# Sums over nine patches and over attended tokens: trees of row additions in place of strided reductions

### What does this kernel compute?

```python
# tokenizer: hw windows of N = 9 patches, H8 = 8 heads of 32
attn = jax.nn.softmax(jnp.einsum('bhnd,bhnkd->bhnk', q * scale, k_), axis=-1)
agg  = jnp.einsum('bhnk,bhnkd->bhnd', attn, v_)          # sum over the nine patches
local_out = red + agg @ la_proj_w + la_proj_b
...
# layers 0 and 1: T = 5 tokens, 16 heads of 16, causal
att = jax.nn.softmax(att, axis=-1)
y   = jnp.einsum('bhqk,bhkd->bhqd', att, v)              # sum over the attended tokens
```

### What was edited?

Each strided reduction over rows becomes additions of whole rows: pairs of halves, then what is left. The intermediate sums go back into the rows of prod or aprod. "link" makes an instruction of VectorE wait for the one before it by a semaphore. Row NPATCH of prod, in which the second group kept the sum of its first six rows, is no longer written. For t = 0 a copy takes the place of the reduction over one row.

```diff
             def window_values_first():
-                ve.tensor_reduce(agg[:, :], prod[:, 0:NPATCH, :].rearrange("p t f -> p f t"), AX.X, ALU.add
-                                 ).then_inc(agg_ready, 1)
+                link(ve.tensor_tensor(prod[:, 0:4, :], prod[:, 0:4, :], prod[:, 4:8, :], ALU.add))
+                link(ve.tensor_tensor(prod[:, 0:2, :], prod[:, 0:2, :], prod[:, 2:4, :], ALU.add))
+                link(ve.tensor_tensor(prod[:, 0, :], prod[:, 0, :], prod[:, 1, :], ALU.add))
+                ve.tensor_tensor(agg[:, :], prod[:, 0, :], prod[:, 8, :], ALU.add).then_inc(agg_ready, 1)
                 ve.wait_ge(agg_ready, 1)
 
             def window_values_second():
...
                 weigh(0, 3)
                 ve.wait_ge(ev["kv"], 2 * NPATCH + 6)
                 link(weigh(3, 6))
-                link(ve.tensor_reduce(prod[:, NPATCH, :], prod[:, 0:6, :].rearrange("p t f -> p f t"), AX.X, ALU.add))
+                link(ve.tensor_tensor(prod[:, 0:3, :], prod[:, 0:3, :], prod[:, 3:6, :], ALU.add))
                 ve.wait_ge(ev["kv"], 3 * NPATCH)
                 link(weigh(6, NPATCH))
                 ve.wait_ge(pe_step["aggT"], 1)
-                ve.tensor_reduce(agg[:, :], prod[:, 6:NPATCH + 1, :].rearrange("p t f -> p f t"), AX.X, ALU.add
-                                 ).then_inc(agg_ready, 1)
+                link(ve.tensor_tensor(prod[:, 0:3, :], prod[:, 0:3, :], prod[:, 6:NPATCH, :], ALU.add))
+                link(ve.tensor_tensor(prod[:, 0, :], prod[:, 0, :], prod[:, 1, :], ALU.add))
+                ve.tensor_tensor(agg[:, :], prod[:, 0, :], prod[:, 2, :], ALU.add).then_inc(agg_ready, 1)
...
                 link(ve.tensor_tensor(aprod[:, 0:t + 1, :].rearrange("p s (h d) -> p s h d", d=HD), v, pr, ALU.mult))
-                ve.tensor_reduce(y[:, t, :], aprod[:, 0:t + 1, :].rearrange("p s f -> p f s"), AX.X, ALU.add
-                                 ).then_inc(y_ready, 1)
+                if t == 0:
+                    last = ve.tensor_copy(y[:, 0, :], aprod[:, 0, :])
+                else:
+                    if t == 3:
+                        link(ve.tensor_tensor(aprod[:, 0:2, :], aprod[:, 0:2, :], aprod[:, 2:4, :], ALU.add))
+                    if t == 2:
+                        link(ve.tensor_tensor(aprod[:, 0, :], aprod[:, 0, :], aprod[:, 2, :], ALU.add))
+                    last = ve.tensor_tensor(y[:, t, :], aprod[:, 0, :], aprod[:, 1, :], ALU.add)
+                last.then_inc(y_ready, 1)
                 ve.wait_ge(y_ready, T * layer + t + 1)
```

### Where does the old version spend its time?

How to read it: one execution, slowest core, us unless ns; L and a number is a source line. 1 busy time by engine, 2 the same in 40 slices (tenths; PEclk the granted TensorE clock), 3 DMA queues, 4 the chain that set the end, 5 groups by cost and what they waited for, 6 DMA issues and landing times.

```text
span 228.1 us, 2959 instructions
## 1 busy us (share of the span) xinstructions
PE 200.3 (88%) x983; PEld 143.6 (63%) x983; DVE 151.8 (67%) x383; ACT 85.3 (37%) x192; POOL 63.2 (28%) x115
## 2 busy tenths in 40 slices
PE   6999999999995998839998799999989894996764
PEld 6678875566784887624487578767655583593332
DVE  0123452844799668883598648835698899898893
ACT  2012156735632764312343325353513201234671
POOL 1066752430415512002000300418511341153100
PEclk9999999999997999995999999999999997699999
DMA  6999999980006970000000000000000000000001
GB/s 151 211 207 257 261 227 242 351 355 13 4 0 237 427 302 3 0 0 0 3 1 0 0 0 3 0 0 1 3 1 0 0 3 0 0 0 0 0 24 37
DMA packets 8634, 18.95 MB, mean 83 GB/s; under 512 B 787, under 2 KB 6291, under 8 KB 7851
## 3 DMA queue, kind: packets, MB, share of 16 engines
q1 hardware_dynamic: 8619, 18.77, 28.9%
HBM read 18.44 MB, written 0.33 MB: 82 GB/s over the span
## 4 chain that ended last, share of the span: by engine, by line
PE 45%; DVE 27%; DMA 8%; ACT 7%; SPq 6%; issue 4%; POOL 2%; DVEq 0%; POOLq 0%; ACTq 0%
PE bank L348 40%; DMA at0p_sb<-in_at0p 8%; PE bank L359 4%; DVE prod L1240 2%; DVE kvb L1362 2%; DVE S L1364 2%; DVE agg L1245 2%; SPq L306 2%; DVE sc L1224 2%; DVE prod L1222 2%; SPq L319 1%; DVE prod L1255 1%; ACT kvb L798 1%; DVE kvb L1389 1%; SPq L316 1%
## 5 line engine op out<-in xcount | busy, mean ns | idle before, releaser
L348 PE MATMUL bank<-cw_sb,x_sb 120*128 120x256 f32 x180 | 42.9, 394 | 1.1 <-DMA cw_sb<-in_cw 0.7
L348 PEld LDWEIGHTS bank<-cw_sb,x_sb 120*128 120x128 f32 x180 | 35.0, 198 | 8.7 <-issue 2.4
L348 PE MATMUL bank<-tw,lnT 128*128 128x256 f32 (+1 forms) x108 | 35.2, 462 | 0.9 <-ACT kvb L798 0.6
L1090 POOL TENSOR_SCALAR veps<-mv 128x1 f32<-128x1 f32 (+1 forms) x35 | 10.3, 294 | 91.4 <-DVE mv L1177 91.1
L798 ACT ACTIVATE kvb<-bank 128x256 f32<-128x256 f32 (+3 forms) x43 | 19.2, 448 | 32.3 <-PE bank L348 25.4
L1176 DVE BATCH_NORM_STATS2 stats<-pe 128x6 f32<-128x256 f32 x18 | 7.6, 425 | 34.8 <-ACT pe L798 34.7
L354 PE MATMUL bank<-ones 128*128 128x128 f32 x162 | 23.2, 303 | 4.3 <-DVE S L1376 2.6
L354 PEld LDWEIGHTS bank<-ones 128*128 128x128 f32 x162 | 21.7, 214 | 6.3 <-DVE S L1376 2.8
L798 ACT ACTIVATE pe<-bank 128x256 f32<-128x256 f32 (+1 forms) x27 | 10.0, 370 | 38.6 <-PE bank L348 34.1
L348 PEld LDWEIGHTS bank<-tw,lnT 128*128 128x128 f32 x108 | 19.5, 195 | 7.5 <-issue 5.3
L1091 POOL TENSOR_TENSOR rstd<-veps,nhalf 128x1 f32<-128x1 f32 (+1 forms) x35 | 22.0, 628 | 2.9
(11 more groups left out here) (207 smaller groups left out, 304.0 us busy)
## 6 DMA issues: line engine op xcount, KB each, us to landing
x_sb<-in_xk SPq DMA_DIRECT2D x5, 900.0 KB, 17.7
gu_sb<-in_moe_gu SPq DMA_DIRECT2D x2, 1024.0 KB, 17.1
x_sb<-in_moe_d SPq DMA_DIRECT2D x1, 1280.0 KB, 5.8
tw<-in_tokw SPq DMA_DIRECT2D x2, 512.0 KB, 18.8
tw<-in_tokw SPq DMA_DIRECT2D x1, 1024.0 KB, 24.8
x_sb<-in_ffg SPq DMA_DIRECT2D x1, 1024.0 KB, 7.9
x_sb<-in_ffu SPq DMA_DIRECT2D x1, 1024.0 KB, 9.9
x_sb<-in_ffd SPq DMA_DIRECT2D x1, 1024.0 KB, 12.0
```

Of the source, the lines that this page charges most:

```text
L348: return te.matmul(o, l, r, start=(c == 0), stop=(c == n - 1))
L1090: link(po.tensor_scalar(veps[0:r, i:i + 1], mv[0:r, i, 1:2], EPS, None, ALU.add))
```

### How fast was the old version?

| what | us |
|---|---|
| median of three (lowest to highest) | 229.37 (228.79 to 230.7) |
| span of the profiled execution | 228.1 |
| TensorE matmul busy | 200.3 (88%) |
| VectorE busy, 383 instructions | 151.8 (67%) |
| ScalarE busy; GpSimd busy | 85.3; 63.2 |
| chain that ended last, by engine | PE 45%, DVE 27%, DMA 8%, ACT 7% |
| one VectorE TENSOR_TENSOR, fp32, 128 x 256; x 512; x 768 | 0.416; 0.682; 0.954 |
| layer 0 on the chain: L1388 products, t = 0 to 3 | 0.30, 0.43, 0.57, 0.70 |
| layer 0 on the chain: L1389 sums, t = 0 to 3 | 0.30, 0.43, 0.60, 1.04 |

### What was predicted before the run?

The prediction took a serial hand-over to bound the kernel around both window sums: VectorE makes agg while TensorE waits to transpose it. Gains of 1.2, 1.25 and 0.4 us (2.85), plus 0.3 for the clock, gave 226.2 us, range 224.4 to 228.0.

### Did it help?

The kernel now needs 1.5% less time.

The changed kernel took 225.65 us (median of four, 225.49 to 226.26) against 229.08 us for the kernel before (median of four, 227.1 to 230.7): a ratio of 0.985, 95% interval 0.980 to 0.990. Twelve later executions of it had a median of 224.72 us against 228.75 (17 executions of the kernel before on the same chip), ratio 0.990 (0.985 to 0.995). Every ratio leaves out executions more than 1.5% above the fastest of their kernel, so it need not be the quotient of the medians beside it; the comparisons by clock further down use all executions.

The account below looks back on a forecast made before the run.

Parts of the forecast that it names:

- the likeliest case: Whole kernel: faster by over 1%, chance 0.70; within 1% had 0.26, slower by over 1% 0.04.
- The second sum: Second window sum: additions end near 98.3 instead of 99.56 us, the last values being evicted late; 1.25 us gained, not 1.9.
- The attention values: Copy and additions replacing the attention-value reductions: about 0.4 us gained in the first layer, nothing counted in the second.
- The first sum: First window sum: four additions with hand-overs take 2.85 us against 4.07 for the reduction; 1.2 us gained.
- a way to no gain: VectorE's chained additions cost more beside GpSimd's than isolated rows say, or TensorE's low clock falls on more work: 229.9 us.
- The clock: Around 68 to 74 and 102 to 108 us: shorter TensorE idle stretches may spare some low clock; 0.3 us.
- first term: Gain counted for the first window sum, from the start of the sum to agg's transposition: 1.2 us.
- clock term: Gain counted for less time at TensorE's low granted clock: 0.3 us.

### Why was the prediction right?

The forecast was 226.2 us (224.4 to 228.0), faster by over 1% as the likeliest case; measured were 225.65 us against 229.08, ratio 0.985 (0.980 to 0.990). Twelve later executions put the ratio at 0.990 (0.985 to 0.995), on the edge of that case.

**Main cause: less VectorE work in three places on the path.** In the profiled executions the first window sum, from its start to the transposition of agg, went from 4.12 to 3.73 us; the stretch from the second window's scores to its transposition from 17.73 to 16.53; and the stretch from the class attention's sum to the next matmul in the first layer, which holds the attention values, from 7.29 to 6.84: 2.04 us, or 2.2 with another 0.15 behind the first transposition. Over all executions (42 before, 16 after) the mean fell by 3.7 us, from 228.96 to 225.28. A straight line of time against mean granted clock, through the 42 executions before, rises by 0.99 us for each 0.01 of clock that is missing; the changed kernel lies 2.7 us under it, and the twelve later executions lie 2.4 us under a line through the 17 of the kernel before that were measured on the same chip. The 0.2 to 0.5 us above 2.2 are not accounted for. That the work counts by itself, and not only the clock, was shown by giving TensorE unused matmuls in both waits: with the reductions that kernel took 227.29 us, with the additions 223.92 (on another chip, at a mean clock 0.008 higher, worth 0.8 us by the line).

**The second sum was right, and why it gains 1.2 and not 1.9 us.** The prediction held that its first addition saves 1.9 us but that 0.6 of it is lost again waiting for the last third of the values, and put the gain at 1.25 us. The trace after shows the wait, 0.71 us on the last eviction, and the gain, 1.20. With this sum alone changed the stretch was 16.54 us, the same, and the kernel took 227.45 us against 228.62; at equal clock it was 1.7 us under the kernel before. In every profile the stretch is 17.7 us with reductions and 16.5 with additions.

**The attention values were right.** About 0.4 us in the first layer was forecast, 0.45 came. For the second layer nothing was counted, and from that matmul to an activation of the feed-forward layer (at 208.50 us before, 202.34 after) nothing is gained: 84.07 us before, 84.11 after, with a stretch of 6.8 us at half the clock in both.

**The first sum was mis-sized, and its path was another: 1.2 us forecast, 0.39 found up to the transposition and 0.54 on the path.** The prices of the four additions, 1.22, 0.68, 0.42 and 0.42 us, came from rows in which VectorE worked alone. In place the first two cost that, and the last two 0.83 us each, since GpSimd added two patches into red at the same moment. The prediction named this only as a way to no gain. With GpSimd's additions held until agg was done, both took 0.43 us and the stretch up to the transposition 2.92 us, so the neighbour was the cause; one of the two ran beside loads at 333 GB/s, so the loads were not. It goes both ways: GpSimd's power instruction took 1.40 us beside the first addition, 0.57 beside the reduction before. The Trainium skill, page "SBUF — State Buffer", section "Who interferes with whom", says that a VectorE instruction with two inputs in SBUF contends with a GpSimd instruction that reads SBUF, and that tensor_reduce on this chip never does. The traces agree: 0.83 us for an addition beside GpSimd's, 0.43 without, while two patch additions of GpSimd took 1.59 us beside the reduction and 1.78 beside the additions.

The prediction also held that TensorE's wait for agg sets the pace behind this sum. At the full clock it does not: the chain runs from the sum through VectorE's normalization of the last patches and GpSimd's patch sums to the second window's queries, for which TensorE waits another 0.54 us. At that clock it is 12.96 us from the sum's start to the second window's scores with additions and 13.50 with the reduction. So holding GpSimd back brought nothing to the end, though the sum was 0.8 us shorter: up to the second window's queries it took 12.56 us against 12.47. In whole executions the first sum's gain could not be seen: with this sum alone changed the kernel took 229.02 us against 228.62, and on average lay 0.2 us above the line.

**The clock was undersized: 0.3 us counted, about 1.0 came.** The mean granted clock rose from 0.968 in 42 executions to 0.978 in 16; at 0.99 us for each 0.01 that is 1.0 us. The reason given, shorter idle stretches of TensorE, is not shown. For it speaks that unused matmuls in both waits, with the reductions left as they were, raised the mean clock to 0.983 and took the median from 228.62 to 227.29 us. Against it, with only the second sum changed, TensorE's wait fell from 2.28 to 1.09 us, and the mean clock of ten executions was 0.965, no higher than before. With only the first sum changed, TensorE idled 2.28 us before the second transposition as ever, and one execution ran at the full clock throughout, in 225.17 us, while others with the same work took up to 232.56. Why the clock of the whole change was higher stays open. The 2.5 us that the first pair of traces shows behind the second sum, where the clock was 0.51 before and 1.00 after, belong to these two executions, and so do the 1.8 us that the changed kernel lost at its end: mean clocks of its 16 executions lay between 0.961 and 0.992.

That the sum came out so close is in part luck: a first term 0.7 us too large and a clock term 0.7 us too small nearly cancelled.

### What carries over to other kernels?

Price an instruction by a row in which the same neighbours are at work: an addition with two inputs cost twice its price beside GpSimd's additions, which the reduction it replaced had not felt. Where another engine waits at the end of a sum, follow the chain behind it before its gain is counted: TensorE waited 2.20 us for the first sum, and yet the next thing that it was late for hung on GpSimd. Compare the stretch between two fixed points in both traces, not the spans: here the stretches lost 2.0 us, and the spans of two executions differed by 4.4. Where executions of one kernel scatter by several us, set time against the mean granted clock of each before a part of the change is judged; here that told parts apart to about half a microsecond.

### What did the hardware show that was not expected?

- A strided reduction over two or three rows cost about as much as a product that reads as many elements, over four rows half as much again. In the first layer the sums of two and three rows of 128 elements took 0.42 and 0.59 us, the products of the same sizes 0.42 and 0.56; over four rows it is 1.03 against 0.69. Over four, six and nine rows of 256 elements the reduction took 1.84, 1.83 and 1.76 ns for each element that it read (1.89, 2.81 and 4.07 us for 1024, 1536 and 2304), while the reduction of scores, over neighbouring elements, took 1.24 (0.95 us for 768). So the tree saved most from four rows on (1.03 us became 0.43 and 0.29); for two rows it replaced 0.42 by 0.29 us, and for three it saved nothing, with two additions of 0.29 for 0.59.
- The time of the kernel before, the same instructions each time, lay between 225.2 and 232.2 us on one core, and the mean granted clock, 1.0 to 0.938, went with it: in these 17 executions the correlation was -0.97.
